# One PSUM input for the steps of the norms and the gate, and six instead of four pairs of heads halved on GpSimd

**Trace summary.** The page is one execution under the profiler, slowest core; times in us unless marked ns, Lnnn a source line. Parts: engine busy times, 40 slices in busy tenths (PEclk is TensorE's granted clock), DMA queues, the critical chain, the costliest instruction groups (busy, mean ns, idle before and its releaser), DMA issues.

```text
span 476.9 us, 10199 instructions
## 1 busy us (share of the span) xinstructions
PE 369.2 (77%) x2508; PEld 328.8 (69%) x2508; DVE 333.1 (70%) x957; ACT 195.3 (41%) x586; POOL 284.4 (60%) x292
## 2 busy tenths in 40 slices
PE   4967999999898683854859797885078999999940
PEld 4966889999786563643647677664068988999930
DVE  3593566444647999899968896989966568556520
ACT  2542744555363230515343526243035544555510
POOL 0007764737864769393875776670067776777771
PEclk9999999999999986796979897988568999999995
DMA  8627886887620000000110101010157774676610
GB/s 241 250 71 240 235 227 195 225 202 212 200 76 19 11 11 6 7 11 0 55 52 1 40 6 46 0 44 1 45 180 217 233 196 151 195 209 209 174 38 0
DMA packets 41303, 54.00 MB, mean 113 GB/s; under 512 B 6212, under 2 KB 25818, under 8 KB 40992
## 3 DMA queue, kind: packets, MB, share of 16 engines
q1 hardware_dynamic: 34496, 39.49, 26.8%
q0 software_dynamic: 6176, 13.26, 11.2%
q10 hardware_dynamic: 576, 0.62, 0.5%
HBM read 41.93 MB, written 12.32 MB: 114 GB/s over the span
## 4 chain that ended last, share of the span: by engine, by line
PE 40%; DVE 19%; issue 16%; POOL 16%; DMA 3%; ACT 2%; DVEq 1%; POOLq 0%; ACTq 0%
PE bank L1232 14%; PE bank L1222 13%; POOL outer_all L298 5%; POOL rows L401 4%; PE bank L1184 3%; PE bank L1282 3%; PE bank L1178 3%; PE bank L1316 2%; DVE st L716 2%; PE bank L1214 2%; POOL qS L458 2%; DMA const_sb<-in_const 1%; POOL out_x L420 1%; ACT o_n L541 1%; DVE hT_b L940 1%
## 5 line engine op out<-in xcount | busy, mean ns | idle before, releaser
L387 POOL DMA_INDIRECT ring<-rows_d,token_in x92 | 88.0, 957 | 99.1 <-DVE token_in L900 72.3
L1222 PE MATMUL bank<-slot_xT,w_ring 128*128 128x128 f32 x736 | 103.2, 282 | 6.1 <-DVE hT_b L940 5.3
L1222 PEld LDWEIGHTS bank<-slot_xT,w_ring 128*128 128x128 f32 x736 | 93.1, 196 | 9.4 <-DVE hT_b L940 7.3
L940 DVE TENSOR_SCALAR hT_b<-bank,b_cur 128x128 f32<-128x128 f32 x184 | 55.9, 345 | 38.3 <-PE bank L1222 31.1
L1282 PE MATMUL bank<-outer_all,decay_sb 128*128 128x256 f32 x256 | 72.8, 412 | 12.0 <-POOL outer_all L298 8.1
L1282 PEld LDWEIGHTS bank<-outer_all,decay_sb 128*128 128x128 f32 x256 | 50.6, 207 | 29.2 <-issue 9.1
L298 POOL TENSOR_TENSOR outer_all<-qkv 128x512 f32<-128x512 f32 x60 | 63.4, 1084 | 1.7 <-ACT qkv L610 1.6
L1232 PE MATMUL bank<-w_sb,hT_a 128*128 x368 | 60.5, 288 | 3.7 <-issue 0.7
L572 ACT ACTIVATE hT_a<-bank,b_cur 128x128 f32<-128x128 f32 x184 | 57.5, 364 | 12.2 <-PE bank L1222 11.3
L1232 PE MATMUL bank<-w_sb,hT_b 128*128 x368 | 56.8, 277 | 0.0
L991 DVE TENSOR_REDUCE o_in<-qS 128x64 f32<-128x256 f32 (+1 forms) x64 | 53.6, 856 | 3.5 <-POOL qS L458 3.5
(11 more groups left out here) (127 smaller groups left out, 579.6 us busy)
## 6 DMA issues: line engine op xcount, KB each, us to landing
w_ring<-in_w1t SPq DMA_DIRECT2D x92, 256.0 KB
rows_d<-rows SPq DMA_DIRECT2D x8, 512.0 KB, 3.0
y_d<-y_sb SPq DMA_DIRECT2D x46, 64.0 KB
rows<-in_x SPq DMA_DIRECT2D x8, 256.0 KB, 7.8
w_sb<-in_w2t SPq DMA_DIRECT2D x1, 2048.0 KB, 9.4
rows_d<-rows SPq DMA_DIRECT2D x8, 256.0 KB, 2.3
ring<-rows_d,token_in POOLq DMA_INDIRECT x92, 4.1
decay_sb<-in_decay SPq DMA_DIRECT2D x1, 1024.0 KB
```

Of the source, the lines that this page charges most:

```text
L387: pool.indirect_dma_start(n_in_ring(G) if layer_of(G) == 0 else in_ring(G), None, rows_d[u], bass.IndirectOffsetOnAxis(ap=token_in[u][:, j ...
L940: last = nc.vector.tensor_scalar(hT_b[G % 2][:, f * P:(f + 1) * P], bank_b[:, f * P:(f + 1) * P], b1_cur[G % 2][:, 2 + f:3 + f], 0.0, ALU. ...
L1222: last = mm(to[:, f * P:(f + 1) * P], w1_ring[G % W1_BUFS][:, (2 * half + f) * P:(2 * half + f + 1) * P], slot_xT[G % 2][:, :], start=True ...
```

**Old kernel.**

| what | before |
| --- | --- |
| time, median of 3 runs (lowest to highest) | 478.96 us (478.88 to 479.79) |
| the profiled execution's own time | 478.87 us |
| its span in the profile | 476.9 us |
| busy PE, DVE, ACT, POOL | 369.2, 333.1, 195.3, 284.4 us |
| granted TensorE clock, mean | 0.907 |
| DVE busy, POOL busy in 197 to 215 us | 16.55, 15.46 of 18 us |
| DVE busy, POOL busy in 251 to 269 us | 16.38, 13.13 of 18 us |
| first `times_q` of turns 2, 3, 4 and 5 starts at | 196.94, 225.15, 249.24, 271.81 us |

**Computes.**

```python
x = x + 0.5 * ffn(layernorm(x))      # x: 4 x 1024 x 128; the best of 8 experts per token, 512 wide
x = x + attn(layernorm(x))
x = x + 0.5 * ffn(layernorm(x))

def attn(x):                          # 16 heads of 8; s: slope of the head; chunks of 128 tokens
    q, k, v = silu(x @ Wq), silu(x @ Wk), silu(x @ Wv)
    scores = einsum('bhid,bhjd->bhij', q, k) * mask          # exp(-s (i - j)) for i >= j
    o = scores @ v + lam_q * (q @ kv)                        # kv: the state carried from chunk to chunk
    kv = lam_c * kv + (k * lam_k)^T @ v
    o = (o - mean(o)) * rsqrt(var(o) + 1e-5) * gamma + beta
    return (o * sigmoid(x @ Wg1 @ Wg2)) @ Wo
```

**Modification.** The norm's scratch tiles `mean2`, `var` and `tt` move to PSUM (the end of bank 5), and the steps are rearranged so that a step with two tensor inputs reads one from PSUM; there is one more dependent step. The normalised output is scaled in place in PSUM (`o_nT` goes), and the gate reads it there. The transposes of xn and q move to banks 3 and 6, and the waits follow. GpSimd halves six of eight pairs in turns 0 to 6 instead of four. `front` comes before the last two sums, and ScalarE's tanh of the gate before its copy for the router. The expert passes' output banks become 7 and 6.

```diff
-        o_nT = sb("o_nT", [P, BATCH * P])
-        mean2, var, yy, tt, uu = (sb(n, [P, LN_W]) for n in ("mean2", "var", "yy", "tt", "uu"))
+        spread2, gap, yy, uu = (sb(n, [P, LN_W]) for n in ("spread2", "gap", "yy", "uu"))
+        ln_bank = bank[5]
+        mean2, var, tt = (ln_bank[:, 512 - (i + 1) * LN_W:512 - i * LN_W] for i in range(3))
-        helped = lambda n, h: n < STEPS - 1 and h % 2 == 0
+        helped = lambda n, h: n < STEPS - 1 and h % 4 != 3
-        SMALL = 11
+        SMALL = 12
@@ output_copy
-                wait(act, gated, k - 1)
-                nc.scalar.activation(o_nT[:, :], bank[3][:, :], ACT.Identity, bias=gb_sb[:, 1:2],
+                nc.scalar.activation(bank[3][:, :], bank[3][:, :], ACT.Identity, bias=gb_sb[:, 1:2],
@@ small
                 if i == 0:
-                    nc.vector.tensor_tensor(mean2[:, c], st[:, c, 1], st[:, c, 4], ALU.add)
-                    stt(out=var[:, c], in0=st[:, c, 2], scalar=D * EPS, in1=st[:, c, 5], op0=ALU.add, op1=ALU.add)
-                    ins = nc.vector.tensor_tensor(tt[:, c], st[:, c, 1], st[:, c, 4], ALU.subtract)
+                    nc.vector.tensor_reduce(var[:, c], st[:, c, 2::3], AX_X, ALU.add)
+                    ins = nc.vector.tensor_reduce(mean2[:, c], st[:, c, 1::3], AX_X, ALU.add)
                 elif i == 1:
-                    ins = nc.vector.tensor_tensor(uu[:, c], tt[:, c], tt[:, c], ALU.mult)
+                    nc.vector.tensor_scalar(spread2[:, c], var[:, c], D * EPS, None, ALU.add)
+                    stt(out=gap[:, c], in0=st[:, c, 1], scalar=2.0, in1=mean2[:, c], op0=ALU.mult, op1=ALU.subtract)
+                    ins = stt(out=tt[:, c], in0=st[:, c, 1], scalar=2.0, in1=mean2[:, c], op0=ALU.mult, op1=ALU.subtract)
...
-                elif i in (4, 7):
-                    ins = nc.vector.tensor_tensor(tt[:, c], yy[:, c], yy[:, c], ALU.mult)
+                elif i in (5, 8):
+                    ins = nc.vector.tensor_tensor(tt[:, c], var[:, c], yy[:, c], ALU.mult)
...
+                elif i == 11:
                     ins = stt(out=rstd[par][:, c], in0=tt[:, c], scalar=15 / 8, in1=yy[:, c], op0=ALU.add, op1=ALU.mult)
@@ gate
-                nc.vector.scalar_tensor_tensor(out=o_gT[:, :], in0=gateT[s.par][:, :], scalar=1.0, in1=o_nT[:, :],
+                nc.vector.scalar_tensor_tensor(out=o_gT[:, :], in0=gateT[s.par][:, :], scalar=1.0, in1=bank[3][:, :],
@@ attention on VectorE
                         turn_small(k, 2 * h + 1, min(2 * h + 2, SMALL + 1), lo, hi)
+                        if h == PAIRS - 2 and k + 1 < STEPS:
+                            front(step(k + 1))
                         sum_d(here, h)
-                if k + 1 < STEPS:
-                    front(step(k + 1))
@@ TensorE
 def norm_transpose(s):
-                wait(pe, qdT_done, s.n)
-                transpose4(bank[5], lambda b: xn[:, b * D:(b + 1) * D], xnT_ready)
+                wait(pe, gated, s.n - 2)
+                transpose4(bank[3], lambda b: xn[:, b * D:(b + 1) * D], xnT_ready)
 def carry_product(s):
-                pe.wait_ge(gate_done, s.n + 1)
+                pe.wait_ge(qdT_done, s.n + 2)
 def q_transpose(s):
-                transpose4(bank[5], lambda b: qkv[s.par][:, b * 3 * D:b * 3 * D + D], qT_ready)
+                wait(pe, gate_done, s.n)
+                transpose4(bank[6], lambda b: qkv[s.par][:, b * 3 * D:b * 3 * D + D], qT_ready)
```

More of the change, by code:

```diff
@@ L273, in build @@
         ROUTE_TURN = SPLIT[1][0] - 1 + 3
-        xT_bank, bank_a, bank_b, y_bank = bank[0], bank[1], bank[2], bank[6]
+        xT_bank, bank_a, bank_b = bank[0], bank[1], bank[2]
+        y_bank = [bank[7], bank[6]]
         counts_bank = bank[5]
-        router_bank = [bank[4], bank[7]]
-        SMALL = 11
+        router_bank = [bank[4], bank[6]]
+        SMALL = 12
         halved_by = lambda n, h: sum(helped(m, j) for m in range(n + 1) for j in range(PAIRS) if (m, j) <= (n, h))
@@ L587, in attn_front @@
                 wait(act, gate_ready, s.n - 1)
-                nc.scalar.activation(xnT[s.par][:, :], bank[5][:, :], ACT.Copy).then_inc(xnT_copied, 1)
+                nc.scalar.activation(xnT[s.par][:, :], bank[3][:, :], ACT.Copy).then_inc(xnT_copied, 1)
                 if s.n >= 2:
@@ L604, in copy_first_xn @@
                 act.wait_ge(xnT_ready, 1)
-                nc.scalar.activation(xnT[0][:, :], bank[5][:, :], ACT.Copy).then_inc(xnT_copied, 1)
+                nc.scalar.activation(xnT[0][:, :], bank[3][:, :], ACT.Copy).then_inc(xnT_copied, 1)
             def first_qkv(first):
@@ L657, in attention @@
                     age_carry(k - 1)
+                if k >= 0:
+                    gate_tanh(step(k))
                 if 0 <= k - 3:
@@ L660, in attention @@
                 if k >= 0:
-                    gate_tanh(step(k))
                     act.wait_ge(ln_ready, ln_turn(k) + 1)
@@ L731, in small @@
                 elif i == 1:
-                    ins = nc.vector.tensor_tensor(uu[:, c], tt[:, c], tt[:, c], ALU.mult)
+                    nc.vector.tensor_scalar(spread2[:, c], var[:, c], D * EPS, None, ALU.add)
+                    stt(out=gap[:, c], in0=st[:, c, 1], scalar=2.0, in1=mean2[:, c], op0=ALU.mult, op1=ALU.subtract)
+                    ins = stt(out=tt[:, c], in0=st[:, c, 1], scalar=2.0, in1=mean2[:, c], op0=ALU.mult, op1=ALU.subtract)
                 elif i == 2:
-                    ins = stt(out=var[:, c], in0=var[:, c], scalar=4.0 / D, in1=uu[:, c], op0=ALU.mult, op1=ALU.add)
+                    ins = nc.vector.tensor_tensor(tt[:, c], tt[:, c], gap[:, c], ALU.mult)
@@ L735, in small @@
                 elif i == 3:
+                    ins = stt(out=var[:, c], in0=spread2[:, c], scalar=4.0 / D, in1=tt[:, c], op0=ALU.mult, op1=ALU.add)
+                elif i == 4:
                     ins = nc.vector.tensor_scalar(yy[:, c].bitcast(I32), var[:, c].bitcast(I32), -0.5, RSQRT_MAGIC,
                                                   ALU.mult, ALU.add)
-                elif i in (4, 7):
-                    ins = nc.vector.tensor_tensor(tt[:, c], yy[:, c], yy[:, c], ALU.mult)
-                elif i == 5:
-                    ins = stt(out=uu[:, c], in0=tt[:, c], scalar=-0.5 / 4, in1=var[:, c], op0=ALU.mult, op1=ALU.mult)
+                elif i in (5, 8):
+                    ins = nc.vector.tensor_tensor(tt[:, c], var[:, c], yy[:, c], ALU.mult)
@@ L743, in small @@
                 elif i == 6:
-                    ins = stt(out=yy[:, c], in0=uu[:, c], scalar=1.5, in1=yy[:, c], op0=ALU.add, op1=ALU.mult)
-                elif i == 8:
-                    ins = stt(out=uu[:, c], in0=tt[:, c], scalar=ROOT_3_8 / 4, in1=var[:, c], op0=ALU.mult, op1=ALU.mult)
+                    ins = stt(out=tt[:, c], in0=tt[:, c], scalar=-0.5 / 4, in1=yy[:, c], op0=ALU.mult, op1=ALU.mult)
+                elif i == 7:
+                    ins = stt(out=yy[:, c], in0=tt[:, c], scalar=1.5, in1=yy[:, c], op0=ALU.add, op1=ALU.mult)
@@ L748, in small @@
                 elif i == 9:
-                    ins = stt(out=tt[:, c], in0=uu[:, c], scalar=-10 / 8 / ROOT_3_8, in1=uu[:, c], op0=ALU.add, op1=ALU.mult)
+                    stt(out=uu[:, c], in0=tt[:, c], scalar=ROOT_3_8 / 4, in1=yy[:, c], op0=ALU.mult, op1=ALU.mult)
+                    ins = stt(out=tt[:, c], in0=tt[:, c], scalar=ROOT_3_8 / 4, in1=yy[:, c], op0=ALU.mult, op1=ALU.mult)
                 elif i == 10:
+                    ins = stt(out=tt[:, c], in0=tt[:, c], scalar=-10 / 8 / ROOT_3_8, in1=uu[:, c], op0=ALU.add, op1=ALU.mult)
+                elif i == 11:
@@ L952, in add_y @@
                         to = bias_ = x_in_ring(G)
-                    nc.vector.scalar_tensor_tensor(out=to, in0=y_bank[:, 0:D], scalar=0.5, in1=bias_,
+                    nc.vector.scalar_tensor_tensor(out=to, in0=y_bank[l][:, 0:D], scalar=0.5, in1=bias_,
                                                    op0=ALU.mult, op1=ALU.add).then_inc(y_done, 1)
@@ L971, in front @@
                 wait(dve, inter_ready, s.n - 1)
-                nc.vector.tensor_tensor(per_batch(qdT[s.par][:, :]), per_batch(bank[5][:, :]),
+                nc.vector.tensor_tensor(per_batch(qdT[s.par][:, :]), per_batch(bank[6][:, :]),
                                         cst("decay_q").unsqueeze(1).to_broadcast([P, BATCH, P]),
@@ L1090, in _ @@
             dve.wait_ge(wr_summed, 1)
-            nc.vector.tensor_copy(wr_sum[:, :], bank[6][:, 0:EXPERTS]).then_inc(wr_sum_copied, 1)
+            nc.vector.tensor_copy(wr_sum[:, :], bank[7][:, 0:EXPERTS]).then_inc(wr_sum_copied, 1)
             dve.wait_ge(const_loaded, 16)
@@ L1231, in down @@
                         h = (hT_a, hT_b)[f // 2][G % 2]
-                        last = mm(y_bank[:, 0:D], h[:, f % 2 * P:(f % 2 + 1) * P], w2_sb[:, bass.ds(expert[G] + f * D, D)],
+                        last = mm(y_bank[l][:, 0:D], h[:, f % 2 * P:(f % 2 + 1) * P], w2_sb[:, bass.ds(expert[G] + f * D, D)],
                                   start=(f == 0), stop=(f == FB - 1))
```

(10 more changed lines are left out.)

**Predicted.** Attention was taken as bound mostly by VectorE and the norm's serial chain. Gains of 13 us (turns 1, 2), 7 (turns 3 to 6) and about 2 (turn 0), 22 less 3 for added steps, gave 19 us: 460 us, range 450 to 471.

**Effect.** The kernel now needs 5.6% less time.

The kernel after the change takes 452.31 us (median of four runs, 451.29 to 454.72) against 479.38 us measured beside it: ratio 0.944, interval 0.9396 to 0.9484, about 27 us less. A second comparison on another occasion gave 453.99 us against 479.53 us, ratio 0.9468 (0.9427 to 0.9509), about 25.5 us less. The profiled execution is the longest of the first four, 454.72 us; its span is 452.7 us.

The account below looks back on a forecast made before the run.

Parts of the forecast that it names:

- one 5.35 us step: Turn 2's rstd step from 213.21 us, read as held until five GpSimd products end at 218.53.
- Long steps on the path: Norm steps, turns 2 to 6: excess over 0.17 us a step, about 19 us, most on the path to next products.
- Turns 0, 1 and 2: Attention turns: turn 0 gains about 2 us; turns 1 and 2 fall from about 28 to 21.5, 13 us back.
- the reason given for 21.5: Turns 1 and 2: without waits VectorE needs about 20.4 us, GpSimd with two more adds about 19.5.
- the 8 us that the prediction read: Turn 2's part of the small steps' excess, about 8 of about 19 us in turns 2 to 6.
- Turn 3: Attention turn 3: returns about 1.8 us, as do turns 4, 5 and 6, 7 us for the four.
- Turns 4 to 6: Last attention turns: about 1.8 us back each, within the 7 us given to turns 3 to 6.
- The cost of the added steps: Norm: one more serial step, three more operations, 0.3 to 0.5 us a turn, some 3 us with the lone norms.
- Six pairs instead of four: GpSimd's halving: two more adds a turn cost 2 x 0.7 us, two sums shorten 1068 to 586 ns; nearly neutral.
- The way to slower: Norm: PSUM steps still wait for GpSimd, whose 14 added adds cost 10 us; near 485 us, slower given 0.08.

**Why the prediction was right, and where its terms were off.**

**The main cause is the place of the norm's operands.** VectorE's short steps with two SBUF inputs could last as long as the work that GpSimd had in hand; with one input in PSUM they do not. With three scratch tiles alone put back in SBUF, everything else of the change kept, the kernel took 495.3 us instead of 452.3. In that kernel one 8-column step lasted 5.84 us and ended with five GpSimd products, and the next three steps of the norm, with GpSimd idle, took 0.15 us each. The prediction had read this from one 5.35 us step that ended with five products, and from products with one PSUM input that kept 680 ns beside a busy GpSimd; both readings hold. The Trainium skill states it in "SBUF — State Buffer", section "Who interferes with whom": a VectorE instruction with two SBUF inputs contends with a GpSimd instruction that reads SBUF, and one with at most one SBUF input, outside the two-port modes, does not. The trace agrees: 162 ns for the rstd step after the change, 1506 before.

The gate also reads PSUM after the change, and its mean fell from 864 to 684 ns, 1.3 us over seven turns. What it brought, and what `front`, moved ahead of the last two sums, and the earlier tanh brought, was not measured alone.

**Long steps on the path.** The prediction put the excess of these steps on the chain from the norm over ScalarE and TensorE to the next turn. The page of the kernel before shows the waits of that chain (columns: busy us, mean ns, then the idle time before and what ended it):

```profile
L541 ACT ACTIVATE o_n<-o_all,shift,rstd 128x128 f32<-128x128 f32 x32 | 13.2, 482 | 46.4 <-DVE shift L753 46.4
L1178 PE MATMUL bank<-const_sb,o_n 128*128 128x128 f32 x32 | 7.3, 370 | 32.0 <-ACT o_n L541 32.0
```

After the change ScalarE waits 24.0 us there and TensorE 6.8 us. Over the seven turns between first products the small steps shrank by 31.3 us and the turns by 24.3.

**Turns 0, 1 and 2.** The prediction gave turn 0 about 2 us, and it gained 2.7. It shortened turns 1 and 2 from 28 to 21.5 us each, 13 us together; measured were 21.88 and 23.05, 12.1 us together. The sizes came out, but the reason given for 21.5 did not. It said that VectorE needs about 20.4 us without its waits and GpSimd, with two more adds, about 19.5. In the changed kernel VectorE was busy for 15.3 and 16.5 us in these turns and GpSimd for 21.1 and 20.4: GpSimd has the most work in both, and VectorE is far from full. The excess in turn 2 was also more than the 8 us that the prediction read: 14 steps of 0.17 us taken from 11.89 leave 9.5. That the wrong bound lay near the right one is luck.

**Turn 3.** The prediction gave turns 3 to 6 a gain of 1.8 us each. Turn 3 became 1.06 us longer, so there the term was wrong in sign. In that turn VectorE waits 4.18 us for GpSimd's add of pair 6, which stands behind a gather, the adding of its rows and a product. It waited 3.52 us for the same before, and 3.59 us when GpSimd halved four pairs instead of six. So that turn waited for GpSimd already, and the released steps gave nothing back in it.

**Turns 4 to 6** are the mis-sized term of the sum: 10.6 us instead of 5.4. The steps shrank by 1.8 to 2.0 us a turn, as the prediction had it, but the turns shrank by 0.9, 1.9 and 2.1 us more than their steps. About that much came off TensorE's matmuls: it was busy for 1.3, 2.1 and 2.2 us less in these turns, as its granted clock rose from 0.88, 0.90 and 0.89 to 0.96, 1.00 and 1.00 (1.00 is 2.4 GHz throughout; a lower mean has part of the turn at 1.2 GHz). The prediction had no term for the clock. With four halved pairs, and small steps as short, turn 6 took 18.23 us at a clock of 1.00 in one execution and 22.10 us at 0.81 in another, so the shorter sums don't explain the rest. What raised the clock, and whether the change causes it, stays open. That turns 3 to 6 together gained 9.5 us, near the 7.2 said, is two misses of opposite sign.

**The cost of the added steps.** The prediction subtracted 3 us for it. The runs don't show this cost apart, since the turns above contain it. In the records the added steps start about 0.1 us after the one ahead of them, as the steps overlap, which makes 0.2 to 0.3 us for the three in a turn (an estimate from these starts), at or below the lower end of the 0.3 to 0.5 said. For the norms outside the turns no cost is seen: the stretches before and behind the seven turns changed by -0.4 and +0.5 us.

In sum, the prediction added up 19 us, and the profiles give 24.2 and the timed comparisons 25.5 to 27.1. The mechanism was right and explains most of it; the 5 us that the profiles have more are as much as turns 4 to 6 gave above their term.

**Six pairs instead of four.** The prediction called this nearly neutral, and no difference is resolved once the steps read PSUM: 455.0 us with four pairs beside 454.0 with six, intervals overlapping. VectorE saves 0.48 us for each of two sums a turn, GpSimd pays 0.73 us for each and is nearly full in turn 1 (busy for 21.1 of 21.9 us). With the norm in SBUF, six pairs alone took the kernel before from 480.0 to 475.9 us.

**The way to slower** needed the steps to wait in PSUM as well. No small step of the norm in the eight turns lasts over 0.2 us after the change, although GpSimd is busy for 20 to 21 us in each of turns 1 to 3.

**What to carry to other kernels.**

When a short VectorE step takes as long as GpSimd's instruction beside it, look at where its inputs lie: here one of them in PSUM freed it, even at the price of more steps. Count such lengths as waits, though the profile books them as busy time, and follow the chain that they sit in. Then ask what GpSimd itself must finish in the same stretch: turn 3, which already waited for it, gave nothing back. Before a length of a turn is put down to a change, look at TensorE's granted clock in it.

**What the runs showed of the hardware.**

A waiting step does not always get its turn at the next boundary between GpSimd's instructions. In turn 2 of the kernel before, a step that began at 213.21 us waited through all five products; in turn 4, the shift step began at 265.10, while another five products ran from 264.51, and lasted 0.50 us, to about the end of the first product. What decides between the two was not tried.

A step with a single SBUF input was held too. In turn 1 of the kernel before, this one ended at 177.28 us, while GpSimd's adding of rows ran from 175.97 to 177.24 us:

```profile
175.36 1.92 DVE L737 TENSOR_SCALAR yy<-var 128x8 int32<-128x8 int32 x1
```

After the change the same step reads `var` from PSUM. In turn 3 it took 0.16 us, from 218.80, beside a GpSimd multiply that ran from 217.64 to 218.91 us.

A chain of 17 short steps with an unfavourable place of operands can cost more than the 14 that it replaces: the kernel after with its steps in SBUF was 15.2 us slower than the kernel before, and its small steps lasted 63.4 us instead of 53.3. That kernel has six halved pairs and a moved `front` as well, and what each of these adds was not separated. A step's own length hardly differs, 0.15 us from SBUF with GpSimd idle and 0.16 us with one input from PSUM.
